# An RWKV block with a mixture of experts on one core: weight loads reordered, five late sums moved to VectorE, eight small products moved to GpSimd, and every engine's order rewritten

## The chip, the core and the metric

The kernel runs on one core of a Trainium2 chip. Times are device microseconds of one launch. PE is TensorE (PEld its weight loads), DVE is VectorE, ACT is ScalarE, POOL is GpSimd, SP is SyncE, which here only starts DMAs.

## The reference

```python
xn = _layernorm(x)                     # x: 32 x 256 tokens x 128 channels, f32
# s: RWKV time mixing and channel mixing, per batch
h = _ln(xn, ln1_w, ln1_b); hx = shift by one token
xk, xv, xr = h*tm + hx*(1-tm)          # one tm for each
k, v, r = xk @ att_kw.T, xv @ att_vw.T, xr @ att_rw.T
rwkv = sigmoid(r) * wkv_scan(k, v)     # running max and two decayed sums over 256 tokens
x2 = xn + rwkv @ att_ow.T
h = _ln(x2, ln2_w, ln2_b); xk, xr as above
s = x2 + sigmoid(xr @ f_rw.T) * (relu(xk @ f_kw.T)**2 @ f_vw.T)
# g: one shared expert and one of 8 routed experts per token (top 1)
shared = (silu(xn @ sg.T) * (xn @ su.T)) @ sd.T
e = argmax(xn @ gate_w.T); xs = xn * sigmoid(max logit)
g = silu(shared + expert_e(xs))
out = x + s * g
```

## The kernel before

The 8192 tokens are cut into 16 chunks of 512 (two batches each, four tiles of 128 tokens). Each engine runs one list of calls, written out by hand in the order in which it executes them; a call is a small function of that engine, and engines meet only through semaphores. So the place of a call in its engine's list decides what it waits behind.

Start: SP loads chunks of `x` into four buffers (`load_x`), DVE takes statistics (`first_stats`, `first_aggregate`), POOL the power -0.5 (`first`, tile `rs`), DVE `first_bias` (tile `nb`), ACT the normalised chunk (`first_xn`), PE its transpose (`first_transpose`), ACT the copy `first_xt`. Chunks 0 to 10 pass through the shared expert here (`shared_part`).

Routing: PE computes `logits`, DVE chooses experts in four groups of four chunks (`expert_choice`, `expert_rows`; tile `pos`, the row of each token). POOL then writes each of the 64 tiles to DRAM, sorted by expert, with an indirect DMA (`scatter_rows`, L1613). SP reads sorted rows back (`load_rows`) only after all 64; POOL multiplies them by the score (`scale_rows`, L1620), and PE starts on them in `expert_slot(-2)`: a transpose of the first tile (L488). `expert_slot(0)` is the first that multiplies by expert weights (L481). There are 71 tiles.

Attention and channel mixing run per chunk beside all this. Two small 128x512 products per chunk are `make_d1` (tile `d`, h minus its shift, read by `time_mixes`) and `make_rw` (tile `rw`, the input of `attention_out`). For chunks 0 to 3 both are on DVE (L2138, L2145), for 4 to 15 on POOL (L1590, L1606).

End: SP reads the routed outputs back (`RR`, four buffers). For chunks 0 to 10 DVE adds them to the shared output (`final_sum`, L2198). Chunks 11 to 15 pass through the shared expert only now (`late_part`); their `final_sum` is on PE: a 128x512 product of `RR` with the identity (L508) opens the bank into which the shared expert's down product (L516) then accumulates. ACT applies SiLU (`final_part`), DVE multiplies and adds (`final_part`, L2204), and POOL or SP stores.

Of the kernel before, what the change touches and what calls it, by code (L numbers as in the profile page):

```python
# [5 lines left out]
BATCH, SEQ, CH = 32, 256, 128  # L6
TOKENS = BATCH * SEQ
P = 128
CHUNK = 512
# [37 lines left out]
ON_VECTOR = (0, 1, 2, 3, 4, 5, 6, 7, 8, 9, 10)  # L47


def program(nc, x, vecs, cst, att_w, f_kw, f_vw, gate_w, sh_up, sh_dn, ex_w, out):  # L50
# [7 lines left out]
    with ctx:  # L58
# [82 lines left out]
        s_w = sem("vectors_constants_router_loaded")  # L141
# [119 lines left out]
        def _(sp):  # L261
# [5 lines left out]
            for c in range(4):  # L267
                load_x(c)
# [18 lines left out]

            sp.dma_start(out[0:ADDED * CHUNK // 2, :], x[0:ADDED * CHUNK // 2, :]).then_inc(s_pre, 16)
# [42 lines left out]
        def _(pe):  # L331
# [119 lines left out]
            def shared_part(m, q):  # L451
                if q == 0:
                    if m > 1:
                        pe.wait_ge(s_sh, m - 1)
                    elif m == 0:
                        pe.wait_ge(s_xt, 1)
                else:
                    pe.wait_ge(s_tg, 2 * m + 1)
# [40 lines left out]
            def final_sum(m):  # L499
                p = SUMS.index(m)  # L500
                pe.wait_ge(s_fr_in[p % 4], 16 * (p // 4 + 1))
                if any(n not in ON_VECTOR for n in SUMS[:p]):
                    pe.wait_ge(s_fw, p)
                else:
                    pe.wait_ge(s_hx, XTILES)
                    pe.wait_ge(s_xh, XTILES + 4)
                b = RING[2]
                nc.tensor.matmul(b[:, :], ident, RR[p % 4], start=True, stop=False)  # L508
                if m < EARLY:
                    nc.tensor.matmul(b[:, :], ident, part(XT, m, CHUNK), start=False, stop=True).then_inc(s_fy, 1)  # L510
                    return
                pe.wait_ge(s_hs, 2 * m + 2)
                h = HS[m % 2]
                for j in range(TPC):
                    for q in range(EQ):
                        last = nc.tensor.matmul(part(b, j, CH), h[:, q * CHUNK + j * P:q * CHUNK + (j + 1) * P],  # L516
                                                part(SDN, q, CH), start=False, stop=(j + q == TPC + EQ - 2))
                last.then_inc(s_fy, 1)

            pe.wait_ge(s_w, 16 * 3)  # L520
# [3 lines left out]
            shared_part(0, 0)  # L524
            logits(0)
            first_transpose(1)
            shared_part(0, 1)
            logits(1)
            first_transpose(2)
            pe.wait_ge(s_wd, 16)  # L530
            shared_part(1, 0)
            first_transpose(3)
            logits(2)
            receptance(0)
            pe.wait_ge(s_wa, 16)
            key(0)
            logits(3)
            first_transpose(4)
            shared_part(1, 1)
            first_transpose(5)  # L540
            logits(4)
            value(0)
            first_transpose(6)
            logits(5)
            shared_part(2, 0)
            first_transpose(7)
            routing_prefix(0)
            logits(6)
            shared_part(2, 1)
            first_transpose(8)  # L550
            logits(7)
            first_transpose(9)
            shared_part(3, 0)
            z1_transpose(1)
            logits(8)
            first_transpose(10)
            shared_part(3, 1)
            first_transpose(11)
            logits(9)
            shared_part(4, 0)  # L560
            routing_prefix(1)
            value(1)
            key(1)
            first_transpose(12)
            receptance(1)
            logits(10)
            first_transpose(13)
            shared_part(4, 1)
            logits(11)
            first_transpose(14)  # L570
            z1_transpose(2)
            logits(12)
            first_transpose(15)
            shared_part(5, 0)
            logits(13)
            routing_prefix(2)
            pe.wait_ge(s_half, 1)
            attention_out(0)
            logits(14)
            shared_part(5, 1)  # L580
            shared_part(6, 0)
            key(2)
            receptance(2)
            shared_part(6, 1)
            logits(15)
            value(2)
            z1_transpose(3)
            shared_part(7, 0)
            routing_prefix(3)
            shared_part(7, 1)  # L590
            shared_part(8, 0)
            z2_transpose(0)
            shared_part(8, 1)
            shared_part(9, 0)
            key(3)
            value(3)
            shared_part(9, 1)
            ffn_receptance(0)
            pe.wait_ge(s_wf, 16 * 2)
            ffn_key(0, 0)  # L600
            ffn_key(0, 1)
            ffn_key(0, 2)
            ffn_value(0, 0)
            ffn_key(0, 3)
            receptance(3)
            z1_transpose(4)
            attention_out(1)
            shared_part(10, 0)
            ffn_value(0, 1)
            ffn_value(0, 2)  # L610
            shared_part(10, 1)
            ffn_value(0, 3)
            z2_transpose(1)
            shared_down(10)
            ffn_receptance(1)
# [5 lines left out]
            receptance(4)  # L621
            expert_slot(-2)
            ffn_value(1, 0)
            attention_out(2)
            expert_slot(-1)
            ffn_value(1, 1)
            ffn_value(1, 2)
            value(4)
            ffn_value(1, 3)
            z1_transpose(5)  # L630
            expert_slot(0)
# [6 lines left out]
            ffn_key(2, 0)  # L638
            expert_slot(5)
            ffn_key(2, 1)  # L640
            ffn_key(2, 2)
            expert_slot(6)
            receptance(5)
            key(5)
            ffn_key(2, 3)
            expert_slot(7)
            attention_out(3)
            expert_slot(8)
            z1_transpose(6)
            value(5)  # L650
            ffn_value(2, 0)
            ffn_value(2, 1)
            ffn_value(2, 2)
            ffn_value(2, 3)
            expert_slot(9)
# [4 lines left out]
            ffn_key(3, 0)  # L660
            key(6)
            ffn_key(3, 1)
            ffn_key(3, 2)
            expert_slot(12)
            ffn_key(3, 3)
            value(6)
            expert_slot(13)
            attention_out(4)
            z1_transpose(7)
            ffn_value(3, 0)  # L670
            ffn_value(3, 1)
            ffn_value(3, 2)
            receptance(6)
            ffn_value(3, 3)
            expert_slot(14)
# [6 lines left out]
            ffn_key(4, 1)  # L682
            ffn_key(4, 2)
            expert_slot(18)
            ffn_key(4, 3)
            key(7)
            expert_slot(19)
            attention_out(5)
            ffn_value(4, 0)
            expert_slot(20)  # L690
            value(7)
            z1_transpose(8)
            ffn_value(4, 1)
            ffn_value(4, 2)
            ffn_value(4, 3)
            expert_slot(21)
            z2_transpose(5)
            receptance(7)
# [8 lines left out]
            expert_slot(24)  # L707
            attention_out(6)
            ffn_value(5, 0)
            receptance(8)  # L710
            expert_slot(25)
            ffn_value(5, 1)
            ffn_value(5, 2)
            ffn_value(5, 3)
            expert_slot(26)
            value(8)
            z2_transpose(6)
            expert_slot(27)
            z1_transpose(9)
            expert_slot(28)  # L720
            ffn_receptance(6)
            ffn_key(6, 0)
            expert_slot(29)
            ffn_key(6, 1)
            ffn_key(6, 2)
            key(9)
            expert_slot(30)
            ffn_key(6, 3)
# [6 lines left out]
            z1_transpose(10)  # L735
            ffn_value(6, 2)
            ffn_value(6, 3)
            expert_slot(33)
            receptance(9)
            z2_transpose(7)  # L740
            expert_slot(34)
            expert_slot(35)
            ffn_receptance(7)
            ffn_key(7, 0)
# [5 lines left out]
            expert_slot(37)  # L750
# [1950 lines left out]
```

## Time and profile before

| | us |
|---|---|
| median of 3 runs (lowest to highest) | 479.56 (477.47 to 482.75) |
| the profiled execution, its time | 479.12 |
| its span, first to last instruction | 477.3 |
| PE busy | 429.8 (90%) |
| DVE busy | 402.2 (84%) |
| ACT busy | 345.9 (72%) |
| POOL busy | 300.4 (63%) |

The span is what the profiler saw; 1.8 us of the time lie around it. Busy shares are means over stages with different limits, so each stage is read by itself.

### The profile page before, as it was taken

What the parts mean: (1) busy time and instruction counts of PE and PEld (TensorE: products, weight loads), DVE (VectorE), ACT (ScalarE), POOL (GpSimd) and SP (SyncE); (2) the same over time, 40 slices, a digit from 0 to 9 for tenths busy, and PEclk for the clock granted to TensorE, in tenths of its full rate; (3) what the DMA queues carried; (4) which work ended last, traced back from release to release, by engine and by line L of the source; (5) the groups of instructions that cost most, each with busy time, mean ns of one, the idle gap of its engine ahead of it and who ended that gap; (6) DMA issues with size and microseconds to landing.
All of it is one profiled execution on the core that took longest, in us unless ns stands there. A gap on an engine that the chain in (4) does not pass through costs nothing. (4 is left out here: it accounts for less than half of the span.)

```text
span 477.3 us, 9416 instructions
## 1 busy us (share of the span) xinstructions
PE 429.8 (90%) x2645; PEld 326.7 (68%) x2645; DVE 402.2 (84%) x908; ACT 345.9 (72%) x667; POOL 300.4 (63%) x292
## 2 busy tenths in 40 slices
PE   0997979988989999998999898999999979698995
PEld 0575647554657796877788786878787766365773
DVE  5599978999989799879989979698959998987362
ACT  3788757472969796878889686878768859864543
POOL 7135887777768676778587766776668663177000
PEclk9999997999999999999999999999999999699998
DMA  8322651113612645364355445555465523699201
GB/s 265 91 68 78 225 180 52 52 46 97 216 37 45 180 134 154 110 186 149 109 169 181 136 130 138 158 154 172 139 177 164 151 87 95 148 187 188 46 0 45
DMA packets 55060, 61.32 MB, mean 128 GB/s; under 512 B 5905, under 2 KB 43154, under 8 KB 54945
## 3 DMA queue, kind: packets, MB, share of 16 engines
q1 hardware_dynamic: 42672, 47.11, 34.2%
q0 software_dynamic: 11184, 11.94, 11.1%
q10 hardware_dynamic: 1152, 1.67, 1.0%
q8 instruction: 22, 0.36, 0.3%
q14 instruction: 30, 0.24, 0.2%
HBM read 46.97 MB, written 17.59 MB: 135 GB/s over the span
## 5 line engine op out<-in xcount | busy, mean ns | idle before, releaser
L1625 POOL DMA_INDIRECT routed_out<-xh,xs x71 | 83.1, 1170 | 56.5 <-ACT xh L1045 32.8
L481 PEld LDWEIGHTS bank_ring<-xh,ew 128*128 128x128 f32 x568 | 71.2, 192 | 17.6 <-issue 14.5
L1613 POOL DMA_INDIRECT tokens_by_expert<-xn,pos x64 | 68.6, 1072 | 20.7 <-issue 20.7
L481 PE MATMUL bank_ring<-xh,ew 128*128 128x128 f32 x568 | 75.2, 275 | 3.0 <-DVE hx L2191 3.0
L425 PEld LDWEIGHTS bank_out<-fvw,kk 128*128 128x128 f32 x512 | 61.3, 192 | 8.9 <-issue 7.5
L425 PE MATMUL bank_out<-fvw,kk 128*128 128x128 f32 x512 | 63.2, 275 | 0.0
L1620 POOL TENSOR_SCALAR xs<-xs 128x128 f32<-128x128 f32 x71 | 57.0, 806 | 8.3 <-DMA xs<-tokens_by_expert 6.6
L495 PE MATMUL bank_ring<-ew,hx 128*128 128x128 f32 x284 | 43.4, 275 | 0.0
L1014 ACT ACTIVATE kk<-rk 128x512 f32<-128x512 f32 x64 | 39.7, 628 | 1.4
L1035 ACT ACTIVATE px<-bank_ring 128x256 f32<-128x256 f32 x71 | 26.9, 379 | 15.1 <-PE bank_ring L481 14.7
L495 PEld LDWEIGHTS bank_ring<-ew,hx 128*128 128x128 f32 x284 | 37.4, 192 | 0.6 <-ACT xh L1045 0.3
L1599 POOL TENSOR_TENSOR x_sm<-x_sm,minus_half 128x4 f32<-128x4 f32 x16 | 21.5, 1346 | 22.0 <-DVE x_sm L2126 21.7
L987 ACT ACTIVATE z<-x,x_sm 128x128 f32<-128x128 f32 x64 | 26.3, 484 | 12.1 <-DVE x_sm L2131 11.9
L926 ACT ACTIVATE xn<-xi,nb,rs 128x128 f32<-128x128 f32 x64 | 26.3, 483 | 10.2 <-DVE nb L1939 10.1
L415 PE MATMUL bank_fa<-xk,fkw 128*128 128x512 f32 x64 | 33.6, 608 | 0.0
L415 PE MATMUL bank_fb<-xk,fkw 128*128 128x512 f32 x64 | 33.3, 602 | 0.0
L2191 DVE TENSOR_TENSOR hx<-px,bank_ring 128x256 f32<-128x256 f32 x71 | 28.4, 411 | 5.5 <-ACT px L1035 5.5
L1584 POOL TENSOR_TENSOR rs<-ve,minus_half 128x4 f32<-128x4 f32 x16 | 17.9, 1117 | 22.4 <-DVE ve L1933 22.2
L1045 ACT ACTIVATE xh<-bank_ring 128x256 f32<-128x256 f32 (+1 forms) x75 | 27.7, 370 | 4.1 <-PE bank_ring L495 3.8
L2055 DVE TENSOR_TENSOR_SCAN pp<-vectors,bank_k 128x256 f32<-128x256 f32 x32 | 20.2, 672 | 11.2 <-PE bank_k L368 11.2
L1637 POOL DMA_DIRECT2D out<-xn x13 | 17.6, 1728 | 16.3 <-DVE xn L2204 9.3
L465 PE MATMUL bank_ring<-xt,sup 128*128 128x512 f32 x44 | 23.6, 617 | 3.9 <-DVE hs L2172 3.9
(183 smaller groups left out, 1069.0 us busy)
## 6 DMA issues: line engine op xcount, KB each, us to landing
ew<-ex_w SPq DMA_DIRECT2D x71, 384.0 KB, 3.3
xi<-x SPq DMA_DIRECT2D x19, 256.0 KB, 3.1
xs<-tokens_by_expert SPq DMA_DIRECT2D x71, 66.0 KB, 2.7
ew<-routed_out SPq DMA_DIRECT2D x16, 256.0 KB, 2.9
out<-x SPq DMA_DIRECT2D x2, 1664.0 KB, 11.9
out<-xn POOLq DMA_DIRECT2D x13, 256.0 KB, 7.0
routed_out<-xh,xs POOLq DMA_INDIRECT x71, 3.3
tokens_by_expert<-xn,pos POOLq DMA_INDIRECT x64, 2.4
```

What stands on the lines that cost most here:

```text
L415: nc.tensor.matmul((FA, FB)[q % 2][:, :], part(FKW, q, P), XK2[:, :], start=True, stop=True)\
L425: last = nc.tensor.matmul(part(BO, j, CH), KK[:, q * CHUNK + j * P:q * CHUNK + (j + 1) * P], part(FVW, q, CH), start=(q + j == 0), stop=(q ...
L481: last = nc.tensor.matmul(part(GU[n % 2], q, P), part(w, q, P), xt[:, 0:P], start=True, stop=True)
L495: last = nc.tensor.matmul(BX[:, P:P + CH], part(h, q, P), part(w, 2 * EQ + q, CH), start=(q == 0), stop=(q == EQ - 1))
L926: last = nc.scalar.activation(xn_tile(t), part(XI[c % 4], j, P), ACT.Identity, bias=NB[:, t:t + 1], scale=RS[:, t:t + 1])
L1014: nc.scalar.activation(part(KK, q, CHUNK), part(RK, q % 2, CHUNK), ACT.Square).then_inc(s_kk, 1)
L1035: nc.scalar.activation(PX[n % 2][:, :], GU[n % 2][:, 0:EF], ACT.Silu).then_inc(s_px, 1)
L1045: nc.scalar.activation(XH[n % NXH][:, a:b], BX[:, a:b], ACT.Copy).then_inc(s_xh, 1)
L1613: nc.gpsimd.indirect_dma_start(xs_dram, bass.IndirectOffsetOnAxis(ap=POS[:, t:t + 1], axis=0), XN[:, t * XROW:(t + 1) * XROW], None).then_ ...
L1620: nc.gpsimd.tensor_scalar(xs[:, 0:CH], xs[:, 0:CH], xs[:, CH + 1:CH + 2], None, ALU.mult).then_inc(s_xsc, 1)
L1625: nc.gpsimd.indirect_dma_start(routed_dram, bass.IndirectOffsetOnAxis(ap=XS[(n - 2) % NXS][:, CH:CH + 1].bitcast(i32), axis=0), XH[n % NXH ...
L2191: nc.vector.tensor_tensor(HX[n % NHX][:, :], PX[n % 2][:, :], GU[n % 2][:, EF:2 * EF], ALU.mult)\
```

## The change

Loads: of the eight weight loads on ACT's queue three stay (vectors, the identity alone, the router); the other constants, the shared expert's and the attention weights go onto SP's queue among the first four chunks of `x`, and the channel weights behind the last chunk of `x`. There are two semaphores in place of one, so the first steps wait only for vectors and identity.

Sums: `final_sum` of all 16 chunks is on DVE. For chunks 11 to 15 PE computes only the shared expert's down product; DVE adds `RR` to it out of the bank.

Small products: `make_d1` and `make_rw` of chunks 0 to 3 are on POOL too; DVE no longer has these functions.

Orders: the lists of all engines are written in a new order.

```diff
-ON_VECTOR = (0, 1, 2, 3, 4, 5, 6, 7, 8, 9, 10)
         def summed(p):
-            before = sum(1 for m in SUMS[:p] if m in ON_VECTOR)
-            return (s_fd, before + 1) if SUMS[p] in ON_VECTOR else (s_fy, p - before + 1)
+            return s_fd, p + 1
@@ sync
-            for c in range(4):
-                load_x(c)
+            load_x(0)
+            load_x(1)
+            sp.dma_start(SUP[:, :], sh_up).then_inc(s_wu, 16)
+            sp.dma_start(ATT[:, :], att_w).then_inc(s_wa, 16)
+            load_x(2)
+            load_x(3)
+            sp.dma_start(CST[:, P:NCST], cst[:, P:NCST]).then_inc(s_wc, 16)
+            sp.dma_start(SDN[:, :], sh_dn).then_inc(s_wd, 16)
...
+            sp.dma_start(FKW[:, :], f_kw).then_inc(s_wf, 16)
+            sp.dma_start(FVW[:, :], f_vw).then_inc(s_wf, 16)
@@ tensor
             def final_sum(m):
-                p = SUMS.index(m)
-                pe.wait_ge(s_fr_in[p % 4], 16 * (p // 4 + 1))
-                if any(n not in ON_VECTOR for n in SUMS[:p]):
-                    pe.wait_ge(s_fw, p)
-                else:
+                if m == EARLY:
                     pe.wait_ge(s_hx, XTILES)
                     pe.wait_ge(s_xh, XTILES + 4)
+                else:
+                    pe.wait_ge(*summed(SUMS.index(m - 1)))
                 b = RING[2]
-                nc.tensor.matmul(b[:, :], ident, RR[p % 4], start=True, stop=False)
...
@@ vector
-            def make_d1(c):
...
-            def make_rw(c):
...
             def final_sum(m):
...
+                if m < EARLY:
+                    dve.wait_ge(s_sh, m + 1)
+                    y = part(XT, m, CHUNK)
+                else:
+                    dve.wait_ge(s_fy, m - EARLY + 1)
+                    y = RING[2][:, :]
+                nc.vector.tensor_tensor(part(XT, m, CHUNK), y, RR[p % 4], ALU.add).then_inc(s_fd, 1)
```

Place one, POOL among the scatters, from the sixteenth or so on. In the order before, two powers for the second normalisation (`x_sm`, L1599) stand between the scatters, and the first small product comes behind the last scatter:

```order
L1613 DMA tokens_by_expert<-xn,pos 67456x132 x23
L1599 TENSOR_TENSOR x_sm<-x_sm,minus_half 128x4
L1613 DMA tokens_by_expert<-xn,pos 67456x132 x21
L1599 TENSOR_TENSOR x_sm<-x_sm,minus_half 128x4
L1613 DMA tokens_by_expert<-xn,pos 67456x132 x5
L1590 TENSOR_TENSOR d<-h 128x512
L1620 TENSOR_SCALAR xs<-xs 128x128 x5
```

The same stretch of POOL's order now, from the eighteenth scatter or so:

```order
L1606 TENSOR_TENSOR rw<-den_num,lq 128x512
L1613 DMA tokens_by_expert<-xn,pos 67456x132 x3
L1590 TENSOR_TENSOR d<-h 128x512
L1613 DMA tokens_by_expert<-xn,pos 67456x132 x9
L1599 TENSOR_TENSOR x_sm<-x_sm,minus_half 128x4
L1613 DMA tokens_by_expert<-xn,pos 67456x132 x7
L1590 TENSOR_TENSOR d<-h 128x512
L1613 DMA tokens_by_expert<-xn,pos 67456x132 x10
L1606 TENSOR_TENSOR rw<-den_num,lq 128x512
L1613 DMA tokens_by_expert<-xn,pos 67456x132 x4
L1599 TENSOR_TENSOR x_sm<-x_sm,minus_half 128x4
L1613 DMA tokens_by_expert<-xn,pos 67456x132 x3
```

With the rows above and below this piece, four `make_d1` (chunks 1 to 4) and three `make_rw` (0 to 2) now stand between the first scatter and the last, where none stood; `make_rw(3)` stands between the first two `scale_rows`.

Place two, PE where the routed tiles begin. Before, with L383 `receptance(4)`, L488 the transposes of `expert_slot(-2)` and `(-1)`, L425 `ffn_value(1, ...)`, L392 `attention_out(2)`, L375 `value(4)`, L363 `z1_transpose(5)` and L481 the first product of `expert_slot(0)`:

```order
L383 MATMUL bank_fa<-xr,att 128x512
L488 MATMUL bank_ring<-consts,xs 128x128
L425 MATMUL bank_out<-fvw,kk 128x128 x4
L392 MATMUL bank_fb<-att,rw 128x128 x4
L488 MATMUL bank_ring<-consts,xs 128x128
L425 MATMUL bank_out<-fvw,kk 128x128 x8
L375 MATMUL bank_v<-xv,att 128x512
L425 MATMUL bank_out<-fvw,kk 128x128 x4
L363 MATMUL bank_k<-consts,z 128x128 x4
L481 MATMUL bank_ring<-xh,ew 128x128 x4
```

The same calls now (line numbers are some six higher):

```order
L431 MATMUL bank_out<-fvw,kk 128x128 x12
L398 MATMUL bank_fb<-att,rw 128x128 x4
L431 MATMUL bank_out<-fvw,kk 128x128 x4
L369 MATMUL bank_k<-consts,z 128x128 x4
L493 MATMUL bank_ring<-consts,xs 128x128
L389 MATMUL bank_fa<-xr,att 128x512
L493 MATMUL bank_ring<-consts,xs 128x128
L381 MATMUL bank_v<-xv,att 128x512
L486 MATMUL bank_ring<-xh,ew 128x128 x4
```

Up to the first product of `expert_slot(0)` both lists hold the same calls, but the four `ffn_value`, `attention_out(2)` and `z1_transpose(5)` now come ahead of the first routed tile, and `receptance(4)` behind it.

## Rows read from the trace of the kernel before

**Rows 1.** Busy time by stage: PE, PEld, DVE, ACT, POOL; clock, DMA share, GB/s.
```profile
0.00:7.30 7.30, 0.00 (x0) 0.00 (x0) 2.84 (x18) 2.31 (x3) 5.80 (x17) 1.00 0.75 228
...
25.00:50.00 25.00, 22.36 (x133) 16.09 (x131) 24.26 (x106) 22.74 (x50) 12.46 (x12) 1.00 0.25 72
...
150.00:200.00 50.00, 48.09 (x346) 40.55 (x345) 44.83 (x87) 41.41 (x84) 36.66 (x35) 1.00 0.44 129
...
400.00:420.00 20.00, 15.91 (x61) 9.47 (x61) 19.68 (x39) 17.56 (x30) 4.84 (x5) 0.74 0.60 154
420.00:440.00 20.00, 18.49 (x100) 12.88 (x99) 15.94 (x29) 10.34 (x21) 16.48 (x13) 1.00 1.32 188
440.00:460.00 20.00, 20.00 (x105) 13.53 (x104) 7.84 (x21) 10.61 (x20) 2.33 (x2) 1.00 0.26 37
```

**Rows 2.** Timeline of the head, all engines: start, length, engine, line, operation.
```profile
3.85 0.87 DVE L1924 BATCH_NORM_STATS2 bs<-xi 128x6 f32<-128x128 f32 x4 [3.85 <-DMA xi<-x]
...
5.28 0.17 DVE L1933 TENSOR_SCALAR ve<-mv 128x4 f32<-128x4 f32 x1
...
6.29 2.12 POOL L1584 TENSOR_TENSOR rs<-ve,minus_half 128x4 f32<-128x4 f32 x2
...
9.28 0.15 DVE L1939 SCALAR_TENSOR_TENSOR nb<-mv,rs 128x4 f32<-128x4 f32 x1
...
9.46 1.65 ACT L926 ACTIVATE xn<-xi,nb,rs 128x128 f32<-128x128 f32 x4 [1.70 <-DVE nb L1939]
...
11.26 1.08 PE L337 MATMUL bank_fb<-consts,xn 128*128 128x128 f32 x4 [11.26 <-ACT xn L926]
```

**Rows 3.** DVE's timeline: last mix of chunk 0, and first group's rows of tokens.
```profile
22.26 0.75 DVE L2048 SCALAR_TENSOR_TENSOR xr<-d,vectors,h 128x512 f32<-128x512 f32 x1
...
39.68 0.17 DVE L2000 TENSOR_SCALAR xn<-score_tanh 128x16 f32<-128x16 f32 x1
```

**Rows 4.** POOL's timeline: the first, the 26th and the last of 64 scatters.
```profile
42.41 1.24 POOL L1613 DMA_INDIRECT tokens_by_expert<-xn,pos  x1 [2.34 <-issue]
...
83.52 0.96 POOL L1613 DMA_INDIRECT tokens_by_expert<-xn,pos  x1 [0.30 <-issue]
...
138.39 0.96 POOL L1613 DMA_INDIRECT tokens_by_expert<-xn,pos  x1 [0.30 <-issue]
```

**Rows 5.** PE's timeline: `z1_transpose(2)`, `routing_prefix(2)`, first routed transpose, first product of slot 0.
```profile
72.06 1.08 PE L363 MATMUL bank_k<-consts,z 128*128 128x128 f32 x4 [0.94 <-DVE dd L2068]
...
81.44 0.36 PE L354 MATMUL bank_out<-rt,consts 128*128 128x8 f32 x2 [0.38 <-DVE ew L1976]
...
144.32 0.30 PE L488 MATMUL bank_ring<-consts,xs 128*128 128x128 f32 x1 [0.21 <-POOL xs L1620]
...
150.38 1.06 PE L481 MATMUL bank_ring<-xh,ew 128*128 128x128 f32 x8
```

**Rows 6.** The small products by line: durations in ns, minimum, median, maximum.
```profile
L1590 POOL TENSOR_TENSOR d<-h x12: 1029/1054/2006, 139.4 to 387.7; 128x512 f32<-128x512 f32 x12
...
L1606 POOL TENSOR_TENSOR rw<-den_num,lq x12: 1257/1272/2912, 172.3 to 432.2; 128x512 f32<-128x512 f32 x12
...
L2138 DVE TENSOR_TENSOR d<-h x4: 671/684/692, 19.7 to 109.4; 128x512 f32<-128x512 f32 x4
```

**Rows 7.** DVE and POOL side by side in the timeline, near 387 us.
```profile
387.36 1.95 DVE L2164 SCALAR_TENSOR_TENSOR xn<-xi,x 128x512 f32<-128x512 f32 x1
387.70 1.05 POOL L1590 TENSOR_TENSOR d<-h 128x512 f32<-128x512 f32 x1
```

**Rows 8.** The chain that ended last, near its end: start, length, engine, line.
```profile
459.56 0.44 PE bank_fb L398 x4
460.00 0.89 PE bank_out L425 x8
460.89 0.86 PE bank_ring L508 x2
...
468.86 2.69 PE bank_out L425 x24
```

More of the change, by code:

```diff
@@ L585, in _ @@
             logits(15)
-            value(2)
-            z1_transpose(3)
             shared_part(7, 0)
             routing_prefix(3)
+            z1_transpose(3)
             shared_part(7, 1)
@@ L620, in _ @@
             ffn_key(1, 3)
-            receptance(4)
-            expert_slot(-2)
             ffn_value(1, 0)
-            attention_out(2)
-            expert_slot(-1)
             ffn_value(1, 1)
             ffn_value(1, 2)
-            value(4)
+            attention_out(2)
             ffn_value(1, 3)
             z1_transpose(5)
+            expert_slot(-2)
+            receptance(4)
+            expert_slot(-1)
+            value(4)
             expert_slot(0)
@@ L647, in _ @@
             attention_out(3)
+            value(5)
             expert_slot(8)
-            z1_transpose(6)
-            value(5)
             ffn_value(2, 0)
             ffn_value(2, 1)
+            expert_slot(9)
             ffn_value(2, 2)
             ffn_value(2, 3)
-            expert_slot(9)
+            receptance(5)
+            z1_transpose(6)
             z2_transpose(3)
@@ L660, in _ @@
             ffn_key(3, 0)
+            ffn_key(3, 1)
             key(6)
-            ffn_key(3, 1)
             ffn_key(3, 2)
+            ffn_key(3, 3)
             expert_slot(12)
-            ffn_key(3, 3)
             value(6)
+            receptance(6)
+            attention_out(4)
+            ffn_value(3, 0)
             expert_slot(13)
-            attention_out(4)
-            z1_transpose(7)
-            ffn_value(3, 0)
             ffn_value(3, 1)
             ffn_value(3, 2)
-            receptance(6)
             ffn_value(3, 3)
+            z1_transpose(7)
             expert_slot(14)
@@ L741, in _ @@
             expert_slot(34)
+            z1_transpose(10)
             expert_slot(35)
+            ffn_key(7, 0)
             ffn_receptance(7)
-            ffn_key(7, 0)
             expert_slot(36)
@@ L834, in _ @@
             ffn_key(11, 1)
+            key(14)
             ffn_key(11, 2)
+            ffn_key(11, 3)
             expert_slot(65)
-            key(14)
-            ffn_key(11, 3)
             expert_slot(66)
             ffn_value(11, 0)
+            value(14)
             attention_out(12)
-            z1_transpose(15)
             expert_slot(67)
-            value(14)
-            receptance(14)
+            expert_slot(68)
             ffn_value(11, 1)
@@ L848, in _ @@
             ffn_value(11, 3)
+            z1_transpose(15)
             z2_transpose(12)
-            expert_slot(68)
             expert_slot(69)
+            receptance(14)
             expert_slot(70)
             ffn_receptance(12)
+            ffn_key(12, 0)
             expert_slot(71)
-            ffn_key(12, 0)
+            key(15)
             expert_slot(72)
@@ L2368, in _ @@
             differences(4)
+            make_tn(3)
             make_x2(2)
-            make_rw(3)
+            make_s(1)
+            bias_of_x2(2)
+            expert_slot(0)
             weighted_values(4)
-            state_b(4)
-            make_s(1)
-            expert_slot(0)
-            bias_of_x2(2)
-            make_z1(6)
-            present_value(4)
             expert_slot(1)
@@ L2617, in _ @@
             final_part(3)
+            final_sum(9)
+            final_sum(10)
             late_part(12, 0)
             final_part(4)
-            final_sum(9)
             final_part(5)
+            final_sum(11)
+            late_part(12, 1)
             final_part(6)
@@ L2624, in _ @@
             make_tn(15)
+            late_part(13, 0)
+            make_x2(14)
             final_part(8)
-            late_part(12, 1)
-            make_x2(14)
-            final_sum(10)
             final_part(9)
-            late_part(13, 0)
-            final_part(10)
-            final_part(11)
-            make_s(13)
-            bias_of_x2(14)
-            late_part(13, 1)
-            final_part(12)
-            channel_mixes(14)
+            late_part(13, 1)
+            final_sum(12)
+            bias_of_x2(14)
+            final_sum(13)
+            channel_mixes(14)
+            make_s(13)
+            final_part(10)
             late_part(14, 0)
-            final_part(13)
             late_part(14, 1)
```

1204 lines of the change are left out of this document (600 added, 604 removed).

## The prediction

> **What bounds the kernel now.** Read the table by stage first [rows 1]. From 150 us to the end of the routed tiles PE is busy 48.09 of 50 us at full clock: that stage is PE's, and a call taken from another engine there is worth nothing. From 25 to 50 us no single engine is the limit: DVE has 24.26 of 25, ACT 22.74, PE 22.36. At 400 to 420 DVE is the full one (19.68 of 20), while PE idles and its clock falls from 2.4 to 1.2 GHz for a part (granted 0.74 on the mean); at 440 to 460 PE is full again (20.00 of 20) and DVE nearly idle (7.84). So three places can give time: the head, where PE first works at 11.26 [rows 2]; the end, where PE's list is what ends last; and the handover to the routed tiles at 144 us, where PE's wait is only 0.21 us [rows 5], so that PE and POOL's scatters arrive together. This last place is why the eight small products matter: they go into the chain that sets it.
>
> **The head.** Before, DVE takes statistics of three chunks before it makes the first `nb` at 9.28, so `first_xn(0)` starts at 9.46 [rows 2]. Now DVE makes `nb` right behind chunk 0's own statistics. From the rows: `x` at 3.85 (no earlier assumed, though less is queued beside it), `ve` done at 5.45, the power 2.12/2 = 1.06, `nb` 0.15: 6.7. ACT issues three loads ahead of its tables instead of eight, so these are no later than before. That is 2.8 us earlier. It holds further down: PE's second transpose now stands ahead of `logits(0)`, `first_xt(0)` ahead of `first_xn(1)`, and I follow the same durations to the last mix of chunk 0 at 19.7 instead of 22.26 + 0.66 = 22.92: 3.2 us. The loads moved to SP's queue must be there: 256 KB of shared gate and up weights stand third, with about 0.8 MB up to them, at 228 GB/s [rows 1] some 4 us after the first issue, and PE wants them at 10; chunks 2 and 3 of `x` stand behind 0.58 MB more than before, which the same rate prices at 2.5 us, but DVE now wants chunk 2 only at about 9.7. Bounds: 2.8 to 4 us; I take 3.2.
>
> From that mix to `expert_rows(0)` at 39.68 DVE's list is 16.8 us long and packed [rows 3]; the new list between these two has the same work less one small instruction, so the first scatter starts at 42.41 - 3.2 = 39.2.
>
> **The small products.** On DVE they cost 0.684 us each, on POOL 1.054 (`d`) and 1.272 (`rw`) [rows 6]. What counts is where POOL does them. From the first scatter at 42.41 to the end of the last at 138.39 + 0.96 = 139.35 POOL runs without a wait on another engine [rows 4], 96.9 us. Four `make_d1` and three `make_rw` now stand inside it: 4 x 1.054 + 3 x 1.272 = 8.0. The last scatter so ends at 39.2 + 96.9 + 8.0 = 144.2, if none of the seven has to wait. SP reads sorted rows only after all 64, POOL scales, and PE's first transpose came 144.32 - 139.35 = 5.0 after the last scatter [rows 4, 5]: now 149.2, which is 4.9 later.
>
> PE does not lose all of this, as six calls now stand ahead of that transpose and one behind it: four `ffn_value` and `attention_out(2)`, eight passes each, at 0.89, `z1_transpose(5)` 0.44, less `receptance(4)`, one 128x512 product, 0.86: 4.0 [rows 8]. By its own list PE would come there at 144.1 + 4.0 - 3.2 = 144.9, so it idles some 4 us. Then `make_rw(3)` stands between the first two scalings: second transpose 0.6 + 1.27 + 0.9 - 0.6 = 2.2 behind the first, `value(4)` 0.86, and `expert_slot(0)` starts at 152.3, where it was 150.38 [rows 5]. Both lists have the same calls behind it up to the end's rearrangement, so this is **+1.9 us** on the path: the head's 3.2 are gone into POOL's 8.0.
>
> DVE's relief is bounded by 8 x 0.684 = 5.5 us on one side. On the other, POOL's product can hold up DVE: at 387.36 a DVE instruction with two SBUF inputs, of the same shape as the 0.684 one, took 1.95 and ended behind POOL's `d` of 387.70 to 388.75 [rows 7], a price of 1.27; eight such would cost 8 x (1.27 - 0.684) = 4.7. I count 0, as PE has 4 us to spare there and DVE is not what it waits for. The Trainium skill (SBUF — State Buffer, section Who interferes with whom) says that GpSimd and VectorE share one pair of SBUF ports under an exclusive lock, and that a VectorE instruction with two SBUF inputs blocks against a GpSimd one that reads SBUF. By that rule this edit gives VectorE less than the 5.5 us that the instruction lengths promise, and the sum would stay, with the wait at the handover as cover. The row agrees.
>
> **The end.** PE loses five identity products, each a pair of passes, 0.86 [rows 8]: 4.3 us. Three of them (of chunks 13 to 15) lie behind 440, where PE runs without a gap to 468.86 + 2.69 = 471.55: 2.6 us that fall straight out of the end. The other two lie in 420 to 440, where PE is 18.49 of 20 [rows 1]; I count them too. DVE gains five sums of the size of 0.684, 3.4 us: one comes between packed calls near 420, four where DVE is mostly idle (7.84 of 20); each now holds the bank against PE's next `final_sum`, which waits for the sum before it, and DVE runs that ahead by one `late_part`. At 400 to 413, DVE's new list from `make_x2(13)` to `channel_mixes(13)` is about 1 us longer (a `make_s` and a `final_part` more, a scan less on its way), so PE may idle 1.2 us longer there. Bounds: -4.3, and -2.6 + 1.2 = -1.4 if only the three count; I take **-4.3**, since the chain of chunk 15 beneath PE's list (product, statistics, normalise, transpose) has as much PE work between its ends as before.
>
> At nothing: one more pair of table loads on ACT, covered by ACT's idle 28% of the span, and 2.6 us if they fall where ACT is full, at 25 to 50; the channel weights, issued behind the last chunk of `x` and wanted only by the first `ffn_key`; `make_s`'s extra wait, its own predecessor.
>
> **Sum.** Against the profiled execution of 479.12 us (span 477.3 and 1.8 around it): 479.12 + 1.9 - 4.3 = 476.7. The median of the runs is 0.44 above that execution, so 477.2, or 0.5% less than 479.56. A measurement of this kernel tells about 1% from no change (its own runs spread over 477.47 to 482.75), so the bounds of "same" are 474.8 and 484.4.
>
> **Rivals.** *The handover is not later* (B). If the scatters start earlier than 39.2, or POOL's products cost less than their length there, PE keeps the head: 479.6 - 3.2 - 4.3 = 472.1, and DVE's relief could add up to 5.5, 466.6. For it: DVE and ACT are full there, so each 0.684 freed can move the routing forward. Against it: POOL has no slack between its scatters [rows 4], and the products are added inside.
>
> *POOL stalls at the head of its queue* (C), the rival on the slow side. The list of POOL is executed in order, so a `make_d1` whose `h` is not made holds every scatter behind it. Its place is `make_d1(2)` behind the 26th scatter, at 83.52 + 0.96 - 3.2 + 1.05 + 1.27 = 83.6 [rows 4]: PE's `z1_transpose(2)`, which feeds it, ran at 72.06 before and now stands behind `routing_prefix(2)`, which ran at 81.44 [rows 5]; some 3 us of transposes and ACT passes later, `h` would come at 84.5 at the old pace, at 81.3 with the head's 3.2. `make_d1(3)` behind `routing_prefix(3)` and `make_rw(2)` are of the same kind. Each microsecond of waiting moves `expert_slot(0)` by one; from 2.4 us in all the gain is gone. Three waits of about 1.7 are 5, and a PE that then idles 9 us may fall to half clock behind it, as it did at 400 to 420, where the mean of 0.74 took up to 0.26 x 20 = 5.2 [rows 1]; half of that, 2.6. 477.2 + 5 + 2.6 = 484.8.
>
> *The loads do not come earlier* (D). If chunk 2's `x`, now behind weights, or the identity is late, the head stays at 11.26 and everything to the handover is 3.2 later than in my sum: 480.4.
>
> **How the numbers follow.** Forecast (A) 0.42, B 0.26, C 0.22, D 0.10. A spreads from 473 to 481 with the bounds of the end (-4.3 to -1.4) and of the head (2.8 to 4). Faster by over 1%: most of B (0.22) and the lower fifth of A (0.10), 0.32. Slower by over 1%: a little over half of C and a little of D and A, 0.16. The rest, 0.52, is within 1%. For 8 in 10 the range reaches into B to 469 and takes C's price, to 485; both signs hold much of the chance, and A's own range is 473 to 481.
>
> **What would show it.** First transposition on PE at about 8.5; first scatter near 39; the last one ending at 144 or later, with seven small products between; a wait of PE for POOL's scaling or for the copy behind it of some 4 us before the first routed transpose, at about 149; `expert_slot(0)` at 152; no L508 pairs, and PE without a gap over the last 28 us or so. I am wrong if PE does not wait there (B), if POOL shows idle time released by ACT's `h` or `lq` between scatters (C), or if the end does not shrink by about 4 because DVE's sums or POOL's stores come last.

## The result and the profile after

| | us |
|---|---|
| median after, 10 runs (lowest to highest) | 471.26 (469.92 to 476.7) |
| median before, 10 runs beside it | 479.51 (476.0 to 482.75) |
| ratio, 95% interval | 0.9841 [0.98, 0.9883] |
| profiled execution after, its time and span | 472.57 and 470.8 |

The kernel became 8.2 us, or 1.6%, faster. 477.2 was forecast, with a chance of 0.52 for "within 1%" and 0.32 for more than 1% faster, which is what came; the range of 469 to 485 holds the result.

The stages answer to [rows 1] (PE, PEld, DVE, ACT, POOL; clock, DMA share, GB/s):

```profile
25.00:50.00 25.00, 22.22 (x123) 14.98 (x124) 23.83 (x97) 20.71 (x45) 12.53 (x13) 1.00 0.27 78
150.00:200.00 50.00, 49.11 (x342) 40.25 (x341) 45.18 (x93) 40.73 (x82) 38.64 (x37) 1.00 0.45 132
400.00:420.00 20.00, 15.27 (x66) 9.49 (x65) 17.50 (x33) 15.36 (x26) 7.20 (x5) 0.91 0.68 170
420.00:440.00 20.00, 20.00 (x116) 14.24 (x115) 16.48 (x34) 12.44 (x24) 11.73 (x9) 1.00 1.15 160
440.00:460.00 20.00, 20.00 (x109) 13.78 (x108) 12.13 (x27) 12.74 (x24) 4.93 (x4) 1.00 0.39 41
```

PE is now full from 420 on (18.49 of 20 before), its mean granted clock from 400 to 420 is 0.91 of 2.4 GHz instead of 0.74, and from 150 to 200 it is busy 49.11 of 50 instead of 48.09, in the stage that the prediction had left alone. The clock is not the change's doing: three of the kernels tried below keep the lists of before in that stretch, and they too have 0.91 there.

The head, in ScalarE's and TensorE's timeline, as in [rows 2]:

```profile
6.91 1.65 ACT L925 ACTIVATE xn<-xi,nb,rs 128x128 f32<-128x128 f32 x4 [1.33 <-DVE nb L1948]
...
8.70 1.09 PE L343 MATMUL bank_fb<-consts,xn 128*128 128x128 f32 x4 [8.70 <-ACT xn L925]
```

The first `xn` starts 2.55 us earlier. GpSimd's timeline, the first scatter, `make_d1(2)` and the last scatter, as in [rows 4]:

```profile
39.83 1.24 POOL L1613 DMA_INDIRECT tokens_by_expert<-xn,pos  x1 [2.30 <-DVE pos L2017]
...
84.15 1.04 POOL L1590 TENSOR_TENSOR d<-h 128x512 f32<-128x512 f32 x1 [1.13 <-ACT h L954]
...
144.93 1.48 POOL L1613 DMA_INDIRECT tokens_by_expert<-xn,pos  x1 [0.17 <-issue]
```

And TensorE's first routed transpose and first product of `expert_slot(0)`, as in [rows 5]:

```profile
152.41 0.27 PE L493 MATMUL bank_ring<-consts,xs 128*128 128x128 f32 x1
...
154.68 1.05 PE L486 MATMUL bank_ring<-xh,ew 128*128 128x128 f32 x8
```

The first scatter comes 2.6 us earlier, but the last ends 7.1 later (146.41 after 139.35) and the first routed product starts 4.3 later. The transpose has no wait in brackets: TensorE came late by its own list. So at 154 us the changed kernel was behind, and won 8.2 us nevertheless.

These are two executions, and such starts differ by some 2 us from one execution to the next. The kernel before and three of those tried below, which share its lists up to this place, start the product at 150.4 to 152.8; the changed kernel and three that share its lists start it at 152.8 to 154.7. On the means it is 1.5 us later, and not 4.3.

The changed kernel made up 5.2 us between the first and the last of the routed up products (389.79 - 150.38 = 239.4 before, 388.89 - 154.68 = 234.2 after; this is called **the routed stage** below). The other gain is the end, from the last of these products to the end of the span: 87.5 before, 81.9 after. TensorE's largest waits in the routed stage of before (150 to 390 us; line waited for, total, times, longest) were these:

```profile
PE bank_fb L404 <- DVE xr L2155: 5.6, 6, 1.5
PE bank_ring L481 <- DVE hx L2191: 3.0, 4, 1.3
```

And of after:

```profile
PE bank_ring L486 <- DVE hx L2189: 2.2, 4, 1.2
PE bank_k L369 <- DVE z L2049: 1.1, 1, 1.1
```

The wait for `xr`, the input of `ffn_receptance` that VectorE's `channel_mixes` makes, is gone. At 5.6 us it is about as long as the gain of the stage. What removed it is what the experiments had to find.

### The profile page after: what moved, and what is told of

Read it like the earlier page. It is cut to its first block and busy times, and to the rows that moved or that the text cites. A ratio compares the mean times of both kernels' runs of the same rounds, so it can differ in the third digit from the quotient of the medians.

```text
span 470.8 us, 9423 instructions
## 1 busy us (share of the span) xinstructions
PE 429.0 (91%) x2635; PEld 324.4 (69%) x2635; DVE 401.2 (85%) x905; ACT 344.1 (73%) x669; POOL 315.4 (67%) x300
## 5 line engine op out<-in xcount | busy, mean ns | idle before, releaser
L1625 POOL DMA_INDIRECT routed_out<-xh,xs x71 | 86.9, 1225 | 24.2 <-issue 15.0
L1613 POOL DMA_INDIRECT tokens_by_expert<-xn,pos x64 | 69.7, 1088 | 19.7 <-issue 17.4
L1620 POOL TENSOR_SCALAR xs<-xs 128x128 f32<-128x128 f32 x71 | 60.9, 862 | 6.4 <-DMA xs<-tokens_by_expert 4.9
L431 PE MATMUL bank_out<-fvw,kk 128*128 128x128 f32 x512 | 64.7, 276 | 0.6 <-ACT kk L1013 0.6
L1599 POOL TENSOR_TENSOR x_sm<-x_sm,minus_half 128x4 f32<-128x4 f32 x16 | 19.0, 1188 | 25.8 <-DVE x_sm L2135 25.6
L1606 POOL TENSOR_TENSOR rw<-den_num,lq 128x512 f32<-128x512 f32 x16 | 22.1, 1379 | 10.7 <-DVE den_num L2115 4.4
L1584 POOL TENSOR_TENSOR rs<-ve,minus_half 128x4 f32<-128x4 f32 x16 | 16.7, 1043 | 17.6 <-DVE ve L1942 17.5
```

Source lines behind the costliest of these rows:

```text
L431: last = nc.tensor.matmul(part(BO, j, CH), KK[:, q * CHUNK + j * P:q * CHUNK + (j + 1) * P], part(FVW, q, CH), start=(q + j == 0), stop=(q ...
L1613: nc.gpsimd.indirect_dma_start(xs_dram, bass.IndirectOffsetOnAxis(ap=POS[:, t:t + 1], axis=0), XN[:, t * XROW:(t + 1) * XROW], None).then_ ...
L1620: nc.gpsimd.tensor_scalar(xs[:, 0:CH], xs[:, 0:CH], xs[:, CH + 1:CH + 2], None, ALU.mult).then_inc(s_xsc, 1)
L1625: nc.gpsimd.indirect_dma_start(routed_dram, bass.IndirectOffsetOnAxis(ap=XS[(n - 2) % NXS][:, CH:CH + 1].bitcast(i32), axis=0), XH[n % NXH ...
```

## The experiments

Each was timed beside the kernel before on the same chip; ratios are to that kernel, whose median was 479.0 to 479.6 each time.

**Is the gain of the routed stage in its order?** The four lists of the changed kernel, between `expert_slot(0)` and `expert_slot(70)`, put back into the order before, without any other edit. One of the places, on GpSimd:

```diff
             scale_rows(17)
+            expert_rows_out(12)
             scale_rows(18)
-            rstd_of_x2(4)
-            scale_rows(19)
-            expert_rows_out(12)
             make_rw(5)
+            scale_rows(19)
+            rstd_of_x2(4)
             make_d1(7)
             expert_rows_out(13)
```

> The changed kernel, with the calls from expert_slot(0) to expert_slot(70) on PE, DVE, ACT and POOL put back into the order they have before; head, handover and end stay as changed. Theory 1, the new order of the routed stage is worth the 4.5 us that this stage is shorter in the changed trace (150.38 to 393.55 before, 154.68 to 393.36 after): about 471.3 + 4.5 = 475.8, with PE waiting for VectorE's xr again for about 5 us. Rival theory 2, the stage is shorter because VectorE and ScalarE come to the handover with more work done: the order does not matter, 470 to 472.5.

Measured: 475.38 us, ratio 0.9919 [0.9898, 0.994], 4.1 slower than the changed kernel. The stage takes 240.0 and the wait is back:

```profile
PE bank_fb L410 <- DVE xr L2151: 5.9, 6, 1.5
```

The reverse, the kernel before with only this stage in the new order (the same edit with the signs exchanged):

> The kernel before, with only the calls of the routed stage (expert_slot(0) to expert_slot(70)) in the changed kernel's order. Theory 1 (order): 479.5 - 4.5 = 475.0. Theory 2 (lead at the handover): no gain, 478.5 to 480.5.

Measured: 474.74, ratio 0.991 [0.9875, 0.9946], 4.8 faster than before; the stage takes 235.4, with no wait for `xr`. Both ways agree: by the medians the new order of this stage is worth 4.1 to 4.8 us, by the ratios 3.7 to 4.3, about half of the result. The theory of a lead at the handover falls.

**Which move in the order?** The first guess was `key(c)`: VectorE waited for it 9.4 us in the old order, and in the new one it stands earlier in TensorE's list.

```diff
@@ tensor, kernel before (chunks 5, 7, 12, 13, 14 likewise)
             ffn_key(4, 1)
+            key(7)
             ffn_key(4, 2)
...
             ffn_key(4, 3)
-            key(7)
             expert_slot(19)
```

> The kernel before with five calls of one engine moved and nothing else: on TensorE the key transposes and projections of chunks 5, 7, 12, 13 and 14 stand where the changed kernel has them, 2 to 5 places earlier. Theory 1a (the routed stage lost its time in the loop key -> decays on VectorE -> mixes -> next receptance, because key stood too late in TensorE's list): VectorE's wait for bank_k, 9.4 us in 6 in the routed stage before, and TensorE's wait for xr, 5.6 us in 6, go to under 2 us each, and the median goes from 479.5 to 475 to 476.5. Theory 1b (the gain of the new order of that stage is spread over many moves, or VectorE's own order has to follow): xr's waits stay at 3 us or more and the median stays within 1.5 us of 479.5.

Measured: 479.11, ratio 1.0001 [0.9968, 1.0035]: nothing, and the stage takes 239.9. VectorE's wait did shrink. Its rows of before, then of this kernel:

```profile
DVE pp L2055 <- PE bank_k L368: 9.4, 6, 1.9
DVE hx L2191 <- ACT px L1035: 5.5, 5, 1.5
```

```profile
DVE hx L2191 <- ACT px L1035: 11.1, 8, 2.1
DVE pp L2055 <- PE bank_k L368: 3.2, 2, 1.8
```

The wait only moved to the next producer, and TensorE's for `xr` stayed at 4.9. The theory of the late keys falls: VectorE's idle time was not what held TensorE.

**What made `xr` late.** Behind one of the six waits, the timeline of before (VectorE, GpSimd, TensorE):

```profile
315.34 1.85 DVE L2155 SCALAR_TENSOR_TENSOR xr<-d,vectors,h 128x512 f32<-128x512 f32 x1
...
315.58 1.05 POOL L1590 TENSOR_TENSOR d<-h 128x512 f32<-128x512 f32 x1
...
317.25 1.16 PE L404 MATMUL bank_fb<-att,xr 128*128 128x128 f32 x8 [1.12 <-DVE xr L2155]
```

`xr` took 1.85 where its median is 0.752, because GpSimd's attention `d` ran beside it; the 1.10 are TensorE's wait of 1.12. At 223.23 the channel mixing's `d` on VectorE took 2.29 instead of 0.68, and TensorE waited 1.20 at 226.36. In the new order GpSimd's `d` falls elsewhere:

```profile
339.76 0.75 DVE L2151 SCALAR_TENSOR_TENSOR xr<-d,vectors,h 128x512 f32<-128x512 f32 x1
340.43 2.12 DVE L2151 SCALAR_TENSOR_TENSOR xk<-d,vectors,h 128x512 f32<-128x512 f32 x1
...
340.97 1.03 POOL L1590 TENSOR_TENSOR d<-h 128x512 f32<-128x512 f32 x1
...
340.92 1.06 PE L410 MATMUL bank_fb<-att,xr 128*128 128x128 f32 x8
```

Here `xk` is stretched, which is wanted later than `xr`; TensorE takes `xr` without a wait. So the next run took `d` off GpSimd and left the order before as it was:

```diff
@@ gpsimd, kernel before (chunks 4 to 15)
-            make_d1(7)
@@ vector
+            make_d1(7)
             time_mixes(7)
```

> The kernel before, its order untouched, with the shift differences d of the attention of chunks 4 to 15 taken from GpSimd and put on VectorE directly ahead of each chunk's three mixes (chunks 0 to 3 have theirs there already). In the routed stage before, each of GpSimd's eleven d, 1.05 us, stretches the VectorE instruction that it overlaps: d 2.29 instead of 0.68 at 223.23, xr 1.85 and 1.77 instead of 0.75 at 315.34 and 338.81, z 1.48 at 290.40, xn 1.5 at 265.42, a scan 2.5 at 246.90, and TensorE's six waits for xr (5.6 us in all) stand 0 to 3 us behind five of these. Theory 9 (the place at which GpSimd's d falls on VectorE's chain ahead of the channel mixes is what the old order of the routed stage lost): the six waits shrink to under 2.5 us in all, VectorE gains 12 times 0.68 behind the mixes, and the median goes from 479.5 to 475.5 to 477.5. Theory 10 (the order of the four lists itself, not the stretched instructions): the waits for xr stay at 4.5 us or more, and the median is 479 to 482.

Measured: 473.48, ratio 0.9878 [0.9833, 0.9923], 6.1 faster than before, by an edit in the direction opposite to the change's. It is more than the 2 to 4 expected; the stage takes 232.3, 7.1 less. TensorE's wait for `xr` and the durations of `xr` (ns, minimum, median, maximum) in this kernel:

```profile
PE bank_fb L404 <- DVE xr L2143: 1.2, 2, 0.7
```

```profile
L2143 DVE SCALAR_TENSOR_TENSOR xr<-d,vectors,h x16: 751/752/753, 117.4 to 455.7; 128x512 f32<-128x512 f32 x16
```

None of the 16 is stretched any more. VectorE's busy time between the first and the last up product fell from 213.53 to 211.81 us, although it had ten instructions more there. Two other explanations are closed by the trace of before: between 150 and 390 us it shows no wait of VectorE for GpSimd's `d` and none of TensorE for GpSimd, and VectorE's wait for GpSimd's powers is 3.7 us in both kernels, so neither a late `d` nor a busy GpSimd explains the gain. The wait for `xr` is 4.4 of the 7.1; TensorE's wait for `hx` fell by another 2.2, from 3.0 to 0.8.

A gentler form left `d` on GpSimd and moved it by one call:

```diff
@@ gpsimd, kernel before (chunks 6 to 13; chunk 10 by three calls)
             rstd_of_x2(4)
-            make_d1(7)
             expert_rows_out(13)
+            make_d1(7)
```

> The kernel before with d of chunks 6 to 13 still on GpSimd but one call later in its list (three later for chunk 10), so that it starts some 1.3 us later and falls behind the channel mixes of VectorE instead of on d and xr; nothing else moved. Theory 9: TensorE's waits for xr go from 5.6 us to under 3 us, VectorE waits for d ahead of the time mixes by 1 to 3 us in all instead, which TensorE does not feel, and the median goes to 476 to 478. Theory 10: waits for xr at 4.5 us or more, median 479 to 481.

Measured: 478.33, ratio 0.9985 [0.996, 1.001], no difference that can be told, just above the 476 to 478 expected. The wait for `xr` came to 3.2 us, just above the 3 expected. Three of the six waits went (those at 226, 317 and 341 us before), and a new one came at 184, since the `d` of chunk 6 now fell on VectorE's `d`:

```profile
181.19 2.29 DVE L2152 TENSOR_TENSOR d<-h 128x512 f32<-128x512 f32 x1
...
181.86 1.05 POOL L1590 TENSOR_TENSOR d<-h 128x512 f32<-128x512 f32 x1
...
184.32 1.16 PE L404 MATMUL bank_fb<-att,xr 128*128 128x128 f32 x8 [1.21 <-DVE xr L2155]
```

TensorE also waited 1.4 us for `xk`, which it had not done before, and the stage took 239.0. So the wait can be put in at a place as well as taken out, and moving all of GpSimd's `d` by a step only exchanges collisions. In time this run is no evidence either way.

**If that is the cause, order and placement must be substitutes.** Two runs complete a square of four: the changed kernel with all `d` on VectorE in the new order, and the same in the old order of the routed stage (the edit of GpSimd's and VectorE's lists as above, for chunks 0 to 15).

> The changed kernel with all sixteen d on VectorE ahead of each chunk's time mixes; the sixteen rw stay on GpSimd. With those of chunks 0 to 3 alone it was 469.5. Theory 9: in the new order GpSimd's d falls on xn, xk, z and den_num, which TensorE does not wait for, so taking the other twelve off GpSimd gains nothing more in the routed stage (469 to 470.5), and in the stretch up to 440, where VectorE has work for 17 to 18 of each 20 us, its 0.68 each may cost up to 1. Theory 11 (the stretched instructions cost wherever they fall): 467 to 468.5, a new best.

> The changed kernel with the old order of the routed stage (as in the run that put that order back, 475.4) and all sixteen d on VectorE. Theory 9 (the old order lost its time only because GpSimd's d stretched the VectorE instructions ahead of the channel mixes; without GpSimd's d the old order is not worse): the routed stage, from the first routed up product to the last, is some 232 to 234 as in the kernel before with d on VectorE (232.3), against 240.0 with d on GpSimd; with the changed kernel's head and end that gives a span of 464 to 466.5 and a median of 466 to 468.5. Theory 10 (the new order of the stage is better by itself): the stage keeps 237 or more and the median is 472 to 475.

| changed kernel with | old order of the stage | new order of the stage |
|---|---|---|
| `d` on GpSimd | 475.38 [0.9898, 0.994], stage 240.0 | 471.26 [0.98, 0.9883], stage 234.2 |
| `d` on VectorE | 470.11 [0.9773, 0.987], stage 233.5 | 470.13 [0.9775, 0.9858], stage 233.3 |

The order matters where `d` is on GpSimd, by 4.1 us, and not where it is on VectorE. This bears out the theory for the stage; 470.13 in the new order lies within the 469 to 470.5 expected there. The last run's expected median of 466 to 468.5 was missed: the stage was as long as expected and the profiled execution took 468.0, but the six runs spread over 466.93 to 472.06.

The square moves `d` alone, but GpSimd's other product, `rw`, does the same. The wait for `z` in the changed kernel, 1.1 us in the list above, is behind one (VectorE, GpSimd, TensorE):

```profile
333.42 2.30 DVE L2049 TENSOR_TENSOR z<-xn,r 128x512 f32<-128x512 f32 x1
...
333.88 1.28 POOL L1606 TENSOR_TENSOR rw<-den_num,lq 128x512 f32<-128x512 f32 x1
...
335.77 0.66 PE L369 MATMUL bank_k<-consts,z 128*128 128x128 f32 x4 [1.11 <-DVE z L2049]
```

What taking `rw` off GpSimd in this stage would give was not tried.

**The five identity products.** The changed kernel with a 128x512 product put back ahead of each of the five late down products, which overwrites it, so that only TensorE's time is restored:

```diff
                 b = RING[2]
+                nc.tensor.matmul(b[:, :], ident, part(XT, m, CHUNK), start=True, stop=True)
                 pe.wait_ge(s_hs, 2 * m + 2)
```

> The changed kernel, with a 128x512 identity product on PE ahead of each of the five late down products again; the down product then overwrites its result, so only PE's time comes back, and the sums stay on VectorE. As my prediction has it, PE's list ends last over all five: 471.3 + 4.3 = 475.6. If only those behind 435 us count: +2.6 = 473.9. If the end is set by chunk 15's chain or VectorE: 471 to 472.

Measured: 474.57, ratio 0.9929 [0.9898, 0.996]: 3.3 slower than the changed kernel by the medians and 4.2 by the ratios, as the eleven runs spread over 473.4 to 478.74. So the five products are worth 3.3 to 4.2, between the 2.6 and the 4.3 expected. The last one and what follows, in this kernel's timeline:

```profile
454.83 1.02 PE L511 MATMUL bank_ring<-xt,consts 128*128 128x512 f32 x2
455.69 1.95 PE L516 MATMUL bank_ring<-sdn,hs 128*128 128x128 f32 x16
```

**The eight small products.** All eight back on VectorE in the changed kernel, then only the four `d`, then only the four `rw`:

```diff
@@ gpsimd (chunks 0 to 3; make_rw likewise)
-            make_d1(1)
@@ vector
+            make_d1(1)
             time_mixes(1)
```

> The changed kernel with make_d1 and make_rw of chunks 0 to 3 on VectorE again, each just ahead of its reader or where its inputs are ready. Theory 3, POOL's chain of scatters sets the handover: seven products leave it, the last scatter ends at 138 to 139 instead of 146.4, expert_slot(0) starts some 4 us earlier (PE's list then being the limit), and since PE limits what follows, 467 to 468. Rival theory 4, VectorE limits the stretch ahead of the handover and takes the eight products at 0.68 each on its path: 471 to 474.

> The changed kernel with the shift differences d of the attention of chunks 0 to 3 back on VectorE ahead of each chunk's mixes; the products rw of those chunks stay on GpSimd. All eight on VectorE gave 469.8. Theory 7 (what costs is VectorE waiting for d behind the scatters, 3.9 us in 2 before the handover, with TensorE behind it by 1.9): this alone brings it to 469.5 to 470.2, as much as all eight. Theory 8 (what costs is the length of GpSimd's chain, 1 us for each of the eight wherever they stand): half of it, 470.3 to 470.8, with the last scatter's end at some 144.5.

> The changed kernel with the products rw of chunks 0 to 3 back on VectorE; their d stay on GpSimd. Theory 7 (the wait for d is what costs): no gain against the changed kernel, 470.9 to 471.6, and VectorE's waits for d before the handover stay at 3 us or more. Theory 8 (the length of GpSimd's chain): half of the gain of all eight, 470.3 to 470.8.

| small products of chunks 0 to 3 on VectorE | us | ratio | last scatter ends | first routed product |
|---|---|---|---|---|
| none (the changed kernel) | 471.26 | [0.98, 0.9883] | 146.41 | 154.68 |
| all eight | 469.76 | [0.9774, 0.9822] | 142.89 | 151.61 |
| `d` | 469.47 | [0.9762, 0.9834] | 144.77 | 153.06 |
| `rw` | 470.77 | [0.9798, 0.9878] | 143.99 | 152.70 |

The intervals overlap, so this is a tendency: the move to GpSimd costs 1.5 to 1.8, and `d` alone seems to account for it. It fits that VectorE's wait for `d` between 35 and 150 us halves with `d` of chunks 0 to 3 back. Its row of after, and then of that kernel:

```profile
DVE xk L2057 <- POOL d L1590: 3.9, 2, 2.0
```

```profile
DVE xk L2053 <- POOL d L1590: 1.9, 1, 1.9
```

But with `rw` alone back the wait was 1.2 us and not the 3 expected of it, so the two theories are not told apart. With all eight back the last scatter did not come earlier by the 7 to 8 us that the products take, as the first scatter came 1.1 later (40.94) and GpSimd then waited 3.51 for VectorE's variance ahead of a power that stands among the scatters.

**The loads.** The changed kernel with the weight loads back on ScalarE's queue:

```diff
@@ scalar
-            act.dma_start(VEC[:, 0:NVEC], vecs).then_inc(s_w, 16)
-            act.dma_start(CST[:, 0:P], cst[:, 0:P]).then_inc(s_w, 16)
-            act.dma_start(GW[:, :], gate_w).then_inc(s_wc, 16)
+            for dst, src, s in ((VEC[:, 0:NVEC], vecs, s_w), (CST[:, :], cst, s_w), (GW[:, :], gate_w, s_w),
+                                (SUP[:, :], sh_up, s_wu), (ATT[:, :], att_w, s_wa), (SDN[:, :], sh_dn, s_wd),
+                                (FKW[:, :], f_kw, s_wf), (FVW[:, :], f_vw, s_wf)):
+                act.dma_start(dst, src).then_inc(s, 16)
```

> The changed kernel with the loads where they were: all weight loads on ScalarE's queue in their old order, the first blocks of x alone on SP's; everything else as changed. Theory 5 (the head reaches the end: what starts 2.6 us earlier ends 2.6 us earlier, since PE is behind its list from the first scatter on): the first PE transpose goes from 8.7 back to some 11.3 and the first scatter from 39.8 to some 42.4, the handover moves with them, and the median goes from 471.3 to some 473.5 to 474. Theory 6 (the head is covered: before the handover PE waits for other engines by another 2 to 3 us whichever way): the first scatter moves, the first routed product stays within 0.7 us of 153, and the median stays within 1 us of 471.3.

Measured: 471.54, ratio 0.9843 [0.9801, 0.9884], no change. Neither theory was really tried, since the head hardly moved: the first transpose came at 9.36 and the first scatter at 40.31. Of the head's 2.55 us, 0.66 are the loads' and the rest the new order of the first steps.

## Why the prediction was right and where it was wrong

**The routed stage: the step that failed.** The prediction gave the stretch from 150 us to the end of the routed tiles nothing, twice: "a call taken from another engine there is worth nothing", and "Both lists have the same calls behind it up to the end's rearrangement". Measured, the new order is worth about 4 there (4.1 to 4.8 by the medians), and taking `d` off GpSimd 6.1. PE's 48.09 of 50 [rows 1] left 1.9 us in each 50 us. That was read as full, and the waits in that remainder were not opened. The price stood in [rows 7]: VectorE's `xn` at 387.36, stretched to 1.95 by GpSimd's `d`. It was applied to the eight moved products in the head, where it was counted 0, and not to the twelve `d` that were on GpSimd all along, beside a TensorE that had no slack.

**The lock.** The Trainium skill (SBUF — State Buffer, section Who interferes with whom) says that a VectorE instruction with two SBUF inputs contends with a GpSimd instruction that reads SBUF. This case's traces agree: `d`, `xr`, `xk` and `xn`, with two such inputs each, took 1.77 to 2.29 instead of 0.68 to 0.75 beside GpSimd's `d` in the collisions shown here, and less where VectorE's started later than GpSimd's (`xn` 1.36 at 178.79 and 1.50 at 265.42 in the kernel before). The prediction cited the rule and said that "the sum would stay". For the eight products that held roughly: one of them fell on VectorE visibly (`e` at 121.87 took 2.24 instead of 0.74, beside `rw`). In the routed stage the place of such collisions decided some 4 us.

**The head.** First transpose "at about 8.5", 8.70; first scatter 39.2, 39.83. Right in mechanism, 0.6 short in size. With the loads where they were the first transpose still came at 9.36, not at 11.26, so rival D falls.

**The handover.** Forecast 152.3 for the first routed product, or 1.9 later; measured 154.68 in the profiled execution, 152.8 to 153.4 in those of three other kernels with the eight products on GpSimd, and 1.5 later on the means above. Direction and size came out, but not by the path that was forecast, so the size is in part luck. Wrong was "so it idles some 4 us" of TensorE: it came to the transpose at 152.41, not at 144.9, by its own list. Part of the delay arose just ahead: at 144.80 VectorE had waited 1.94 us for the `d` of chunk 4, which stood behind scatters in GpSimd's list, and at 145.60 TensorE 0.75 for the `xk` made from it. TensorE's granted clock from 50 to 75 us was also lower (1.00 is 2.4 GHz), 0.80 to 0.87 in four kernels with the changed lists and 0.91 to 0.96 in four with those of before; why, and what it cost, was not tried. Rival C's mechanism showed at the place it named, `make_d1(2)` at 84.15 waiting for `h`, with 1.13 us and not 1.7 for each of three.

**The end.** -4.3 forecast; the five products measured 3.3 to 4.2 by themselves: the mechanism right, and the size not to be told from it. TensorE's last product ends here, in the chain that ended last, with the row that answers to [rows 8]:

```profile
461.27 3.75 PE bank_out L431 x32
```

Between the two profiled executions the stretch behind the routed stage shrank by 5.6. Over four executions of kernels with the end of before it took 84.6 to 87.5, over six with the changed end 80.3 to 82.0: 4.5 less on the means. What lies beyond the products was not tried alone.

**The sum.** 476.7 was forecast for the profiled execution and 472.57 came: 4.1 less, the size of the routed stage's order. The time is that of rival B (472.1), without B's mechanism, as the handover was later. That the range holds 471.26 is therefore luck: it had been stretched down to 469 for B, and the forecast's own range, 473 to 481, does not hold it.

Taken by stages, on the means over executions of kernels that share a stage's lists, the handover is 1.5 later, the routed stage 5.2 shorter (239.7 to 234.5) and the end 4.5 shorter: all of the -8.2, against +1.9, 0 and -4.3 forecast. The experiments price less of it: by the medians of the runs, -4.1 for the order, -3.3 for the products and +1.5 for the small products make -5.9, and some 2 us stay open, which is what the intervals of these ratios leave to either side.

The fastest kernel tried is the changed one with `d` of chunks 0 to 3 back on VectorE, 469.47; three others, at 469.76 to 470.13, cannot be told from it.

## What to carry to other kernels

Where the bounding engine is 96% busy, list the waits in the other 4% before calling its stage fixed, and follow each to the instruction that came late: is that one as long as its own median? If not, look at what another engine did in that microsecond. An elementwise product on GpSimd is not free work: price it by the VectorE instruction that it falls upon, and ask whether the bounding engine waits for that one.

## What the runs showed of the hardware

In most collisions VectorE's instruction is the one stretched, even where it starts first in the trace: `d` started at 181.19, GpSimd's at 181.86 and took its usual 1.05, and VectorE's ended at 183.48, 0.57 behind it; `xr` at 315.34 ended 0.56 behind GpSimd's (both are shown above). But it can be GpSimd's. In the kernel before, a scan of VectorE, which also reads two tiles of SBUF, took its usual 1.23, and GpSimd's `d` beside it 2.01 instead of 1.05 (VectorE, then GpSimd):

```profile
196.66 1.23 DVE L2085 TENSOR_TENSOR_SCAN bb_aa<-e,ev 128x514 f32<-128x514 f32 x1
...
196.72 2.01 POOL L1590 TENSOR_TENSOR d<-h 128x512 f32<-128x512 f32 x1 [0.66 <-ACT h L955]
```

`hx`, whose second input is a bank of PSUM, was never stretched: 389 to 422 ns over all 71 in that kernel, with GpSimd's `d` running beside one of them at 152.42. The Trainium skill (SBUF — State Buffer, section Who interferes with whom) says that the order of issue decides who blocks. In the first two pairs the one that starts later in the trace is served first, but the trace does not show when each was issued, so no run here decides it.
